# Query and key norms moved from GpSimd's power to two ScalarE activations, in a kernel on eight cores

### What does this kernel compute?

```python
x = x + hyena(layernorm(x))                  # FFT convolutions, order 2
x = x + local_transformer(layernorm(x))      # 2 layers, below
x = x + tril_attention(layernorm(x))
x = x + top2_of_8_experts(layernorm(x))

# one layer of the local transformer: 8 heads of 64, windows of 64 rows
q, k, v = split(shift_token(x) @ wqkv)
q = q / max(norm(q), 1e-12) * q_scale
k = k / max(norm(k), 1e-12) * k_scale
q, k = rotary_xpos(q, k)
o = softmax(masked(8 * q @ k.T)) @ v         # own window and the one before it
x = x + o @ wo
h = layernorm(shift_token(x)) * g + b
a, g = split(h @ w1 + b1)
x = x + (a * gelu(g)) @ w2 + b2
```

### Which lines change?

The unit `rn` goes from GpSimd to ScalarE and becomes two activations, with a semaphore between them: the logarithm, and exp with a scale of -0.5. ScalarE's table sets are now loaded by a helper, which loads a set where the one in place is another: `natural_log_exp_and_others` for `rn`, `ex`, `sc` and `gate`, `gelu_and_others` for `w1`. The orders of all four engines' units, and the PSUM banks, are new. Of them only ScalarE's (whole) and GpSimd's (whole) are given here; VectorE's keeps its units in another order. In TensorE's list five warm-up units of four matmuls now stand ahead of the first transposes.

```diff
     "scalar": """
-        hyT sd spec split cvB split split split split masks split spec split split split cvB split xT sq xT sq vc sq
-        vc qkt qkt sq sq ex qkt qkt vc ex sq pt pt sq ex ex qkt qkt split pt pt sq split ex ot qkt ot qkt split ex
-        fT pt pt w1 w1 w1 ex ex xT pt vc sq ot sq vc pt sq sq ot qkt qkt qkt qkt ex fT ex pt w1 pt w1 split w1 ex ex
-        vc xT pt sq sq split pt vc sq ot sq qkt ot qkt qkt qkt ex ex fT ex w1 vc w1 w1 ex pt pt pt pt zT ot l1p ot
-        sc fT w1 zT w1 w1 exA exA gate gT exA exA zT exA l1p sc exA exA exA zT exA exA gate exA exA gT exA exA exA
-        exA
+        hyT sd spec masks cvB split split split split split spec split split split split cvB xT sq xT sq vc rn sq split sq
+        rn qkt vc qkt split rn sq ex ex qkt pt sq vc qkt pt rn rn sq sq rn split qkt qkt ex ex ot pt pt rn ex ex vc
+        pt qkt qkt rn ot pt ex ex pt pt split split ot fT w1 ot w1 w1 xT fT sq w1 sq w1 w1 rn rn sq sq qkt vc vc rn
+        qkt rn qkt qkt xT ex sq ex sq pt pt rn vc ex sq rn qkt qkt ex rn sq pt pt split qkt vc rn ex qkt split ot ex
+        ot ex ex pt pt pt pt fT w1 w1 w1 ot ot zT l1p sc fT w1 w1 w1 zT exA exA zT exA exA l1p gate exA gT exA sc
+        exA exA zT exA exA exA exA gate gT exA exA exA exA
     """,
     "gpsimd": """
-        lnA lnA rope0 split split split split split lnA lnA rn kr split split rn rn kr rn split split split rn kr rn
-        split rn kr rn sh fl rn rn kr rn kr sh rn fl split split split split rn kr rn rn kr rn sh fl lnA sh fl lnA
-        lnA lnA
+        lnA lnA split split split split split split rope0 split lnA lnA kr split split kr kr split split kr sh split
+        split fl sh fl kr kr kr kr split split sh fl lnA sh fl lnA lnA lnA
     """,
...
+            loaded_set = []
+
+            def load_set(name):
+
+                if loaded_set[-1:] != [name]:
+                    loaded_set.append(name)
+                    nc.scalar.preload_act_table_set(name)
+
...
+            load_set("natural_log_exp_and_others")
             for stage, key in program_of("scalar"):
...
+                elif stage == "rn":
+
+                    l, t, n = key
+                    norms = ss[:, ring("sim", (l, t), 4), 2, n * HEADS:(n + 1) * HEADS]
+                    load_set("natural_log_exp_and_others")
+                    act.wait_ge(sem["ss"], n_of("ss", key))
+                    activation(norms, ss[:, ring("sim", (l, t), 4), 1, n * HEADS:(n + 1) * HEADS], ACT.Ln).then_inc(sem["log_sb"], 1)
+                    act.wait_ge(sem["log_sb"], n_of("log_sb", key))
+                    activation(norms, norms, ACT.Exp, scale=-0.5).then_inc(sem["rnorm"], 1)
...
-                elif stage == "rn":
-                    l, t, n = key
-                    g4, of_heads = ring("sim", (l, t), 4), slice(n * HEADS, (n + 1) * HEADS)
-                    pool.wait_ge(sem["ss"], n_of("ss", key))
-                    g_.tensor_tensor(ss[:, g4, 2, of_heads], ss[:, g4, 1, of_heads], neg_half[:, 0:HEADS],
-                                     ALU.pow).then_inc(sem["rnorm"], 1)
```

More of the change, by code:

```diff
@@ L157 @@
     "tensor": """
[L158 to L167, removed]
@@ L168 @@
-        exB.1 exB.6 exA.0 exB.5 exB.2 zT.4 exB.7 gate.3 exA.0 exA.1 exA.6 exA.4 exB.5 exB.2 gT.3 exA.0 gb.1 exB.6
-        exA.4 exA.7 exB.3 exB.0 exA.1 exB.5 exB.2 exB.6 warm.4
+        warm.0 warm.1 warm.2 warm.3 warm.4 hyT.56 warm.7 hyV.01 spec.2 cvA.3 hyG.4 cvB.57 hyG.6 spec.0 warm.1 cvA.2
+        cvB.35 warm.7 warm.1 hyO.0 warm.2 warm.3 warm.7 xT.1 warm.5 warm.4 qkv.6 qkv.2 xT.3 warm.7 qkv.0 qkv.5
+        warm.4 qkv.1 qkv.7 warm.0 qkt.4 qkt.6 sim.02 qkv.4 qkv.7 qkt.6 qkv.5 qkv.3 pt.0 pt.2 qkt.6 qkv.1 sim.05
@@ new lines @@
+        av.62 qkt.4 qkt.7 ot.6 qkv.2 sim.47 pt.0 pt.5 wo.6 av.30 qkt.5 pt.4 pt.7 qkt.1 ot.2 sim.34 av.05 wo.6 pt.1
+        sh.2 pt.7 ot.0 av.35 fT.6 wo.4 ot.1 w1.7 w1.0 w1.2 wo.3 sh.5 w2.6 xT.4 warm.1 warm.7 fT.0 qkv.3 qkv.2 w1.6
+        w1.1 qkv.5 w1.7 warm.4 qkv.0 qkv.3 warm.6 qkv.4 qkt.1 qkt.6 w2.2 sim.71 qkt.5 qkt.4 xT.0 sim.63 qkv.5 qkv.2
+        pt.4 qkv.0 qkv.7 pt.1 qkv.4 av.51 qkt.0 qkt.6 pt.2 sim.50 pt.6 qkv.3 qkt.7 av.12 ot.6 qkt.7 sim.34 ot.1 wo.5
+        wo.2 warm.7 sh.6 pt.0 pt.1 pt.5 pt.3 av.27 fT.4 av.01 w1.5 w1.3 w1.6 ot.2 ot.7 w2.4 warm.0 wo.1 wo.5 warm.3
@@ L170 @@
+        zT.6 sh.2 l1p.74 sc.01 warm.3 warm.5 warm.6 fT.7 warm.4 warm.3 warm.5 w1.6 w1.2 w1.0 warm.1 zT.4 w2.3 exA.5
+        exA.7 exA.6 exB.1 zT.2 exA.0 gate.4 l1p.35 exA.7 exB.2 sc.64 gT.0 exA.3 gb.7 exA.5 exB.0 exB.3 exA.7 exB.1
+        exB.4 exB.6 zT.5 exB.7 exA.2 gate.0 exA.3 exA.5 exA.1 exA.4 exA.2 exA.6 exA.7 gT.0 exB.3 gb.5 exB.1 exB.0
+        exB.4 exB.5 exB.3 exB.1 exB.2 warm.0 warm.6 warm.4
     """,
     "scalar": """
-        hyT sd spec split cvB split split split split masks split spec split split split cvB split xT sq xT sq vc sq
@@ L173 @@
-        vc qkt qkt sq sq ex qkt qkt vc ex sq pt pt sq ex ex qkt qkt split pt pt sq split ex ot qkt ot qkt split ex
-        fT pt pt w1 w1 w1 ex ex xT pt vc sq ot sq vc pt sq sq ot qkt qkt qkt qkt ex fT ex pt w1 pt w1 split w1 ex ex
-        vc xT pt sq sq split pt vc sq ot sq qkt ot qkt qkt qkt ex ex fT ex w1 vc w1 w1 ex pt pt pt pt zT ot l1p ot
-        sc fT w1 zT w1 w1 exA exA gate gT exA exA zT exA l1p sc exA exA exA zT exA exA gate exA exA gT exA exA exA
-        exA
+        hyT sd spec masks cvB split split split split split spec split split split cvB xT sq xT sq vc rn sq split sq
@@ L178 @@
     """,
     "vector": """
[L180 to L184, removed]
+        lnA lnA lnB lnB bf sd cvB cvC cvI cvB cvC xadd lnA xadd lnB lnA xT lnB rope rope rope xT mx mx rope rope
@@ L185 @@
+        rope nrm nrm mx mx rope mx mx rope nrm nrm wo mx mx nrm nrm wo sh fl nrm nrm fT wo w1 w1 wo w1 sh w2 fl xT
+        fT rope w1 w1 rope w1 rope rope w2 mx mx xT mx mx rope rope nrm rope nrm mx rope nrm nrm mx mx mx wo wo sh
+        fl nrm nrm add2 fT nrm nrm w1 w1 w1 w2 lnA wo lnB wo zT sh l1p sc fl av1 fT lnA add2 w1 lnB w1 w1 zT w2 lnA
+        lnB zT gate l1p sc gb exB av1 lnA exB lnB exB exB zT exB exB exB exB gate gb exB exB exB exB exB exB exB exB
     """,
     "gpsimd": """
-        lnA lnA rope0 split split split split split lnA lnA rn kr split split rn rn kr rn split split split rn kr rn
@@ L217 @@
     "scalar": {
-        "hyT_sb": ("hyT", 2), "spec_sb": ("spec", 2), "sd_sums": ("sd", 1), "cvZ_sb": ("cvB", 1), "xT_sb": ("xT", 1), "mask_sb": ("masks", 1),
+        "hyT_sb": ("hyT", 2), "spec_sb": ("spec", 2), "sd_sums": ("sd", 1), "cvZ_sb": ("cvB", 1), "xT_sb": ("xT", 1), "log_sb": ("rn", 1), "rnorm": ("rn", 1), "mask_sb": ("masks", 1),
         "sq_sb": ("sq", 1), "v_sb": ("vc", 1), "qkT_sb": ("qkt", 1), "exp": ("ex", 1), "pt_sb": ("pt", 1),
@@ L235 @@
     },
-    "gpsimd": {"w_lo": ("split", 1), "ln_rs": ("lnA", 1), "rnorm": ("rn", 1), "kr": ("kr", 1), "edge": ("sh", 1), "y_b2": ("fl", 1),
+    "gpsimd": {"w_lo": ("split", 1), "ln_rs": ("lnA", 1), "kr": ("kr", 1), "edge": ("sh", 1), "y_b2": ("fl", 1),
                "ff_rs": ("sh", 1)},
@@ L919, in _ @@
                     n = HJ[j][1]
+                    load_set("gelu_and_others")
                     act.wait_ge(sem["w1_ps"], n_of("w1_ps", key, 2))
```

### What did one profiled run look like?

One profiled execution on the slowest core, in us unless ns is written; L12 is line 12 of the kernel. 1 busy time (PEld: TensorE's weight loads), 2 busy tenths in 40 slices (PEclk: granted clock), 3 DMA queues, 4 the chain that ended last, 5 costly groups with the idle time before them and its releaser, 6 DMA issues.

```text
span 204.6 us, 4265 instructions; the slowest of 8 cores (198.2 to 204.6 us)
## 1 busy us (share of the span) xinstructions
PE 169.6 (83%) x1524; PEld 145.5 (71%) x1524; DVE 139.3 (68%) x456; ACT 110.3 (54%) x245; POOL 67.7 (33%) x66
## 2 busy tenths in 40 slices
PE   0689987889668899797877796787899798999995
PEld 0588886777446778576757575566788597799994
DVE  5503647699999786469995379994366765398553
ACT  2103640264787748982389972289741556363740
POOL 1102920279965546026584046830101201001000
PEclk9999999999996999999999999999699889999999
DMA  6999991031020000012000021000000000000000
GB/s 127 271 347 324 328 322 45 0 78 30 0 57 0 0 3 2 3 26 52 3 2 3 7 63 39 2 0 15 15 3 0 0 0 3 2 0 3 27 0 26
DMA packets 3814, 11.38 MB, mean 56 GB/s; under 512 B 465, under 2 KB 1746, under 8 KB 3410
## 3 DMA queue, kind: packets, MB, share of 16 engines
q1 hardware_dynamic: 3376, 10.79, 17.8%
q10 hardware_dynamic: 418, 0.33, 0.6%
HBM read 8.99 MB, written 0.26 MB: 45 GB/s over the span
## 4 chain that ended last, share of the span: by engine, by line
PE 37%; DVE 32%; ACT 17%; issue 7%; DMA 4%; SPq 0%; POOL 0%; DVEq 0%; ACTq 0%
PE ps L791 7%; ACT spectra L889 6%; DVE ps L987 5%; DVE t L987 5%; DVE ss L1129 5%; DMA pack_filters<-in_filters 4%; DVE peak L1147 3%; DVE pack_dft L987 3%; PE ps L565 3%; PE ps L497 3%; PE ps L494 3%; PE ps L495 2%; ACT L889 2%; ACT L925 2%; PE ps L517 2%
## 5 line engine op out<-in xcount | busy, mean ns | idle before, releaser
L1364 POOL TENSOR_TENSOR ss<-ss,neg_half 128x8 f32<-128x8 f32 x16 | 26.2, 1638 | 23.9 <-DVE ss L1133 23.5
L889 ACT ACTIVATE spectra<-ps,nm,ss 128x128 f32<-128x128 f32 x64 | 23.7, 464 | 5.0 <-DVE nm L987 5.0
L517 PE MATMUL ps<-still 128*128 128x256 f32 x136 | 21.7, 300 | 0.0
L1333 POOL TENSOR_TENSOR rs<-rs,neg_half 128x2 f32<-128x2 f32 x8 | 5.7, 718 | 45.7 <-DVE rs L987 45.6
L517 PEld LDWEIGHTS ps<-still 128*128 128x128 f32 x136 | 18.7, 198 | 0.6 <-issue 0.2
L964 ACT ACTIVATE pack_experts<-ps,pack_experts 128x256 f32<-128x256 f32 x32 | 12.7, 471 | 7.0 <-PE ps L497 7.0
L791 PE MATMUL ps<-pack_experts 128*128 128x128 f32 x128 | 15.8, 276 | 0.0
L791 PEld LDWEIGHTS ps<-pack_experts 128*128 128x128 f32 x128 | 15.1, 192 | 0.6 <-issue 0.5
L657 PE MATMUL ps<-pack_permute,spectra 128*128 128x128 f32 x64 | 10.8, 297 | 4.2 <-ACT spectra L889 4.1
L1129 DVE TENSOR_REDUCE ss<-sq 128x8 f32<-128x512 f32 x16 | 10.8, 678 | 3.3 <-ACT sq L853 3.3
L853 ACT ACTIVATE sq<-ps 128x512 f32<-128x512 f32 x16 | 9.6, 609 | 5.2 <-PE ps L490 2.7
(11 more groups left out here) (216 smaller groups left out, 486.7 us busy)
## 6 DMA issues: line engine op xcount, KB each, us to landing
pack_experts<-in_experts SPq DMA_DIRECT2D x1, 2120.0 KB, 25.9
vskew<-arena SPq DMA_DIRECT2D x14, 130.0 KB, 2.3
pack_attn<-in_attn SPq DMA_DIRECT2D x1, 1280.0 KB, 15.8
pack_ffn<-in_ffn SPq DMA_DIRECT2D x2, 601.0 KB, 18.2
pack_attn<-in_attn SPq DMA_DIRECT2D x1, 1152.0 KB, 18.9
pack_filters<-in_filters SPq DMA_DIRECT2D x1, 768.0 KB, 9.0
pack_dft<-in_dft SPq DMA_DIRECT2D x1, 704.0 KB, 10.3
pack_rope<-in_rope SPq DMA_DIRECT2D x1, 640.0 KB, 12.2
```

What stands on the lines that cost most here:

```text
L517: last = mm(o[:, 0:CP], still[:, 0:P], still[:, 0:CP], start=True, stop=True)
L889: last = activation(pr[g][:, par, j, :], o[:, j * FRAME:(j + 1) * FRAME], ACT.Exp, bias=nm[:, g, par, j:j + 1], scale=ss[:, ring("sim", (l ...
L1364: g_.tensor_tensor(ss[:, g4, 2, of_heads], ss[:, g4, 1, of_heads], neg_half[:, 0:HEADS], ALU.pow).then_inc(sem["rnorm"], 1)
```

### What were the times without the change?

| what | before |
|---|---|
| median of 3 runs | 205.04 us (204.6 to 206.82) |
| the profiled execution's own time | 206.35 us |
| its span, slowest core (7) | 204.6 us; the cores 198.2 to 204.6 us |
| TensorE matmul (PE) busy | 169.6 us, 83% |
| VectorE (DVE) busy | 139.3 us, 68% |
| ScalarE (ACT) busy | 110.3 us, 54%, with 9 table loads |
| GpSimd (POOL) busy | 67.7 us, 33% |
| chain that ended last | PE 37%, DVE 32%, ACT 17%, issue 7%, DMA 4%, POOL 0% |

### Faster or slower?

Run time went down by 6.9%.

| | before | after |
|---|---|---|
| median | 204.82 us (204.53 to 206.82) | 191.25 us (190.23 to 194.01) |
| span of the slowest core in the profile | 204.6 us | 190.0 us |
| ACT, POOL busy | 110.3, 67.7 us | 112.6, 41.6 us |
| table loads | 9 | 7 |

The ratio is 0.931 (95% interval 0.924 to 0.938): 13.6 us faster, far outside the range of 197.5 to 207.0 us. Ratios, and the times of the kernel before beside the experiments, leave out runs in which one die of the chip ran slower than the other or which took over 1.5% longer than the kernel's fastest, while the medians of the other kernels take in every run.

A forecast was written before the change was run, and what follows sets the result against it. VectorE was taken to bound the start of layer 0, and chains through all three engines the end from 65 us on. 205.0 + 1.1 (activations) - 2.6 (loads) - 1.5 (shorter norm) = 202.0 us, range 197.5 to 207.0.

The forecast's parts named there:

- VectorE is the bound in the first stretch: Start of layer 0: VectorE busy 23.9 of 25 us; from 65 us on no engine full, ScalarE nearer its limit.
- The 26.2 us of powers are worth about nothing, as GpSimd is not on the chain: Norms on GpSimd: 16 powers of 1.64 us removed, 26.2 us, worth about nothing, lacking measurable share of the last-ending chain.
- 32 small activations, 6.5 us of work, 1.1 us on the path: Norms on ScalarE: 32 activations at 0.203 us add 6.5 us; ScalarE's 17% chain share makes that 1.1 us added.
- Two loads less on the chain are 2.6 us: ScalarE in layer 0: four table loads become two, each 1.28 us on the chain, saving 2.6 us.
- A shorter way to the norm lets the orders close gaps, 1.5 us: Sum of squares to norm: about 0.4 us instead of 1.64 lets new orders close some gaps, saving 1.5 us.
- The other side: held together, the gelus leave VectorE idle at the border, about 208 us: Layer border: pair 0's feed-forward waits, VectorE idles 4 to 5 us, about 208 us; slower by over 1%: chance 0.25.

### Why was the prediction wrong?

The main cause of the 13.6 us is the new order of the units, not the norms. With the new orders and the power back on GpSimd the kernel took 191.15 us, against 191.25 with the change and 204.8 before; with the old orders and the norms on ScalarE it took 204.37 us (ratio to before 1.002, 0.997 to 1.007). Inside the orders the largest part is the border between the two transformer layers: with the feed-forward of pair 1 in layer 0 laid behind the ropes of pair 0 in layer 1, and all else new, the kernel took 203.65 us (ratio to before 1.000, 0.995 to 1.005).

Where the time went is read from the timelines of core 3, which had the full clock in both profiles (lengths in us; a rope is the unit that sums the squares and rotates a projection):

| stretch | before | after |
|---|---|---|
| up to the first rope of layer 0 | 38.3 | 36.4 |
| to pair 0's first rope of layer 1 | 47.7 | 53.4 |
| to pair 1's first rope of layer 1 | 29.9 | 16.6 |
| to the end of the last exp of layer 1 | 26.2 | 20.3 |
| to the end | 57.0 | 61.1 |

How the border works: VectorE needs the output of pair 1's layer 0 for its ropes of pair 1 in layer 1. Before, pair 1's feed-forward of layer 0 came behind all four ropes of pair 0 in layer 1, and its gelus stood on ScalarE in one line with pair 0's exps of layer 1 and two table loads. ScalarE was full there (12.0 of 13 us from 105 to 118) and VectorE ran dry (5.9 of 13), and from the start of pair 0's last rope to the start of pair 1's first it took 20.1 us. After, the attention of layer 0 is brought to its end for all tiles first (last exp at 76.6 us instead of 86.5, on the slowest cores) and pair 1's feed-forward is threaded among pair 0's ropes of layer 1: pair 0 starts layer 1 5.7 us later by the table, but pair 1's first rope starts 7.3 us behind pair 0's last, and the border gains 13.2 us. Another 5.8 us are gained in the rest of layer 1, where the exps now all stand ahead of the gelus, and 4.1 us are given back in the tail. That the feed-forward's place is worth this much in the new order is shown by the run with it laid back: there pair 1's first rope came 25.8 us after pair 0's, on a core whose clock was 0.87 in the gap, against 16.6. But VectorE waited there for TensorE, with ScalarE busy for 6.2 of 13 us, so that the full ScalarE made the old gap is read from the timelines and no run isolates it. How the other stretches came about is read from the table too.

Point by point:

- "VectorE is the bound in the first stretch": right, and it stayed so (23.9 and 24.5 us of 25). For the next stretch, 65 to 88 us, the prediction named ScalarE (18.1 of 23 us) as nearer its limit; TensorE was busier, at 20.1.
- "The 26.2 us of powers are worth about nothing, as GpSimd is not on the chain": right. Put back, they cost 191.15 - 191.25 = -0.1 us, which is nothing within the spread of the runs.
- "32 small activations, 6.5 us of work, 1.1 us on the path": the work was 3.6 + 3.3 = 6.9 us, and the path did not notice: taking them out again, with the power back, changed nothing, and neither did putting them into the old orders (204.37 us).
- "Two loads less on the chain are 2.6 us": wrong. Two loads more in layer 0, nine as before, gave 191.2 us. That four loads stood on the chain of the kernel before was true of its order; in the new order one fell into a wait for TensorE, and the other, between a square and a gelu, did not show either. What the two that went had cost in the old order, no run shows: two of the four stood where ScalarE was full. The Trainium skill ("ScalarE: Activation LUTs", section "What ACT_TABLE_LOAD costs") states 1283 ns for the load, which the traces match, and about 1380 ns of drain with it, which they do not: the load at 81.67 us starts right after an activation (81.12 + 0.53) and the next gelu starts at 82.97, so a switch took 1.30 us.
- "A shorter way to the norm lets the orders close gaps, 1.5 us": this is the step that failed. I tied what the new orders could do to the latency of the norm (1.64 us against 0.4), and so gave the largest part of the diff the smallest term. The norm's latency was worth nothing in either set of orders. The gaps were there to be closed without it: VectorE was busy for 22.5 of 30 us from 88 to 118, with 20.1 us between the starts of one pair's last rope and the next pair's first. That lay in the timeline of before, and I read the stages' sums only. The sum rested on 2.6 us for loads and 1.5 us for latency, and neither showed in a run: that the time fell, as forecast, was luck.
- "The other side: held together, the gelus leave VectorE idle at the border, about 208 us": the late start was real and about of that size (5.7 us more from the first rope of layer 0 to pair 0's first of layer 1), but I did not follow it to pair 1, where it is paid back with 13.2 us.

Part of the gain may be TensorE's clock. In the profile before, the four cores at a mean granted clock of 1.000 had spans of 198.2 to 199.0 us and the slowest, at 0.975, 204.6; after, the four at 1.000 had 187.2, 187.3, 187.9 and 190.0. So about 11 us are gained at full clock (medians of those cores, 198.4 to 187.6), and up to 3 more on the slowest core, where the clock fell before (0.90 from 150 to 165 us). This second part was read from the traces only, and no run isolates it.

What stays open: how the gain divides between tile 3's earlier exps, the place of pair 1's feed-forward, and the exps ahead of the gelus in layer 1. Laying pair 0's feed-forward ahead of tile 3's softmax gave 206.8 us, and both feed-forwards laid back gave 217.3, but in both the first projections of layer 1 stood behind tile 3's output projection on TensorE, which the kernel before did not have, and the granted clock was about 0.6 there; so neither prices the old place of that piece. Kernel orders made for the power on GpSimd, and the new front with its five warm-up units, were not tried on their own; the medians over the cores put the first rope of layer 0 at 36.6 us with it and at 37.9 before.

### What carries over to other kernels?

When a diff moves an operation and re-orders everything, price the two apart: on each engine's list, find where work of the next stage is held up by a unit of the last one, and measure the longest stretch in which the engine with the most work runs dry. In a pipeline of two halves, lay the second half's last work of the first layer among the first half's opening work of the next layer and not behind it, if the second half's entry is what the busy engine will wait for next. When a piece of an old order is laid back into a new one, check in the trace that the wait it makes is the old one before its cost is called a share of the gain. A unit's time on the chain (here two table loads of 1.28 us each) is its price in that order only; with other orders it may be zero.

### What did the runs show of the hardware?

With pair 1's feed-forward laid behind pair 0's ropes, TensorE on the slowest core had only 67 matmuls in 13 us while VectorE was dry, and the granted clock there was 0.50, that is 1.2 GHz, where it was 0.99 on both sides and 1.00 in the changed kernel from 88 to 118 us. TensorE had been busy for 1.65 of the 4 us from 100 to 104, still at 1.00, before the clock fell. The chain that everything waited for ran on TensorE at that clock, so a gap in the order made itself longer: 20.6 to 20.7 us on the four cores at 0.50 to 0.56, 17.3 to 17.5 on the four at 0.87 to 0.90. With both feed-forwards laid back the same twelve matmuls (the second product of pair 0's feed-forward) took 2.77 us at 0.50, and 1.60 us at 1.00 in the kernel before. I had not expected that in the middle of a kernel in which TensorE is busy for 84% of the span. The Trainium skill ("TensorE: Matmul & The Clock Gate", section "Part 1: The HAM clock gate") has the same two levels, and the rows agree.

A logarithm of 128 x 8 values takes 0.22 us on ScalarE and an exp 0.21, against 1.64 us for GpSimd's power of the same shape.
